# Attention's first batches: a root moved ahead of gathers, a clearing by DMA, spills from two queues, and an earlier order of products

## Chip, cores and metric

One NeuronCore of a Trainium2 chip. The metric is the device time of one launch in microseconds (us), the median of several runs. All computation is float32 (some operands rounded into two parts that are held as `fp32r`).

## What is computed

Eight batches of 512 tokens, width 128. A first mixture of experts is added to x, then attention with 16 heads of 8, then the second mixture, then two low-rank feed-forward layers around a causal attention. The change lies in the first attention stage, the beginning of it:

```python
x = x + 0.5 * _L0_ffn_ref(_layernorm(x), ...)      # top-2 of 8 experts; its rows are gathered per token
x = x + _L0_attn_ref(_layernorm(x), ...)           # the stage of this document
...
def _L0_attn_ref(x, w_qkv, w_out, b_out):
    q, k, v = (x @ w_qkv), split into 16 heads of 8
    q, k = rope(q), rope(k)                        # x * cos + rotate_half(x) * sin
    scores = q k^T / sqrt(8)
    return softmax(scores) v @ w_out + b_out
```

## The kernel before, in words

The kernel runs three stages one after the other: the first experts (`sort_stage`), attention (`heads_stage`) and a tail. Each engine has an instruction stream of its own, written out by hand; they meet only at semaphores. Nothing is reordered, so what stands behind a waiting instruction in its stream waits too.

`heads_stage` is a software pipeline over batches. `unrolled` calls an `iteration(t)` for t = -4 to 9, and `t.after(n)` is batch t + n (or nothing, where there is none). In iteration t: batch t+4 is fetched (`norm.load` on SP, `norm.gather` on POOL: 8 indirect DMAs of the experts' rows for the four tiles of a batch), batch t+3 is combined, its statistics are made and it is normalised, batch t+2 (`ahead`) is transposed and multiplied with the weights of q and k, batch t+1 (`nxt`) gets V and row maxima, batch t (`now`) its scores, exponentials and values.

The normalisation (class `Norm`, L70 to L110): VectorE makes statistics (`gather_statistics` L71, `aggregate` L81, which signals `var_done`), POOL makes 1/sqrt of the variance (`root`, L88 and L91, signals `rstd_done`), VectorE normalises (`normalise`, L100), TensorE transposes (`transpose`, L110). `Combined.combine_first` (L2439) and `combine_second` (L2449) add the experts' rows of a batch on VectorE; the first needs all eight gathers of that batch.

Within an iteration TensorE, ScalarE (ACT) and VectorE walk 64 steps k, 0 to 63. A dictionary gives the step of each piece of side work: V (product with the weights of v, L1191), XT (transposition of batch `ahead`, L110), Q, QR, K, KR (four products: q, q rotated, k, k rotated, L1117), TURN (turning the row maxima, L1112). `USUAL` is the order from t = 0 on, `FIRST` that of iterations -2 and -1. VectorE multiplies the products with cos and sin one step later (`by_cos` L1349 at Q+1 and K+1, `by_sin` L1353 at QR+1 and KR+1). POOL's `rope` adds them (L1004), ACT rounds (`hi`, L1310, four steps after QR and KR), POOL subtracts (`lo`, L1006).

`hi` and `lo` of q and k are written to DRAM (`spill`, L914: ten DMAs of 128 KB for a batch, two halves `par` of the partitions, parts hi and lo for q, hi, lo and hi for k) and read back in another layout (`expand`, L929: for each quarter of the heads four DMAs of 64 KB into `qx`, four into `kx`, and two rows of zeros, L936). SP issues all of them, and waits in between until the spills of the batch have landed. `qx` and `kx` are double buffers; the rows from MAX_ROW (32) on, of each half of 64, must be finite: VectorE clears those of `qx[0]` (L1402), POOL those of `qx[1]` (L1034).

Row maxima (L1105 on TensorE, L1342 on VectorE) come in 32 pairs of heads and tiles for each batch; those of batch 0 numbered 0 to 15 fall into iteration -1 (one at each odd step up to 31), 16 to 31 into iteration 0 beside the scores (L1086). A quarter of the expansion serves eight of them. Three PSUM buffers form the ring for maxima and scores. In iteration -1, VectorE's order by step is: a maximum at each odd step, `combine_first` of batch 2 at 18 and 20, `combine_second` at 22 and 23, statistics at 30 and 32, normalisation at 36.

The negated maxima go from PSUM to `neg_max` on ACT (L1282) and by DMA into a row of `qx` (`place_max`, L901). ACT writes V to `vx` (L1289) and the transposed batch to `xt` (L1304), and takes exponentials (L1264).

Of the kernel before, what the change touches and what calls it, by code (L numbers as in the profile page):

```python
# [18 lines left out]
P = 128  # L19
# [716 lines left out]
def heads_stage(nc, name, src, whole_src, dst, const, w, r, slots, w_route, r_next, slots_next, down, split_w):  # L736
# [21 lines left out]
             -1: dict(V=1, XT=3, Q=6, QR=9, K=21, KR=24, TURN=(18,) + (None,) * 3)}  # L758
# [8 lines left out]
    with ExitStack() as ctx:  # L767
# [126 lines left out]
        with nc.Block(no_gpsimd_drain=True) as block:  # L894
            @block.sync
            def _(sp):
# [7 lines left out]
                def spill(at):  # L904


                    for n in range(2):
# [4 lines left out]
                        for part, source in enumerate((hi[n], lo[n], hi[n])[:2 + n]):  # L912
                            for par in range(2):
                                sp.dma_start(spilled[at.par, n, par, part].rearrange("d s t -> (d s) t"),  # L914
                                             source[64 * par:64 * par + 64, :].bitcast(F32)).then_inc(spill_done[at.par], 16)

                def expand(at, q):
                    if isinstance(at.u, int) and at.u == 0:

                        sp.wait_ge(set_up, 1)  # L920
                    if isinstance(at.u, int) and at.u == 1:
                        sp.wait_ge(q_filled, 2)
                    slots = slice(2 * q, 2 * q + 2)
                    for n, wide in ((0, qx), (1, kx)):
                        for par in range(2):
# [17 lines left out]
                def iteration(t):  # L943
# [38 lines left out]
                    if at := t.after(3):  # L982
                        if at.u != 1:
                            keep(at)
                        if at.u == 2:
                            keep(t.after(2))
                    if at := t.after(1):
                        place_max(at, 0)
# [9 lines left out]
            def _(pool):  # L998
# [10 lines left out]
                def iteration(t):  # L1009
# [11 lines left out]
                    if at and at.u == 1:  # L1021
# [3 lines left out]
                        norm.gather(pool, t.after(4), (0, 1, 2, 3))  # L1025
                    if at := t.after(3):
                        norm.root(pool, at)
                    if (at := t.after(4)) and at.u == 1:
                        norm.gather(pool, at, (2, 3))
                    if t.u == -2:  # L1030
                        pool.wait_ge(norm.rstd_done, 2)
                        for low in range(2):
                            row = 64 * low + MAX_ROW
                            nc.gpsimd.memset(qx[1][row:row + 32, :, :].bitcast(F32), 0.0).then_inc(q_filled, 1)  # L1034
                            pool.wait_ge(q_filled, low + 1)
# [25 lines left out]
            def _(pe):  # L1061
# [29 lines left out]
                def score_for_max(at, n):  # L1091

                    slot, tile = n // NT, n % NT
                    if n == 0 and at.u < 2:
# [3 lines left out]
                        if at.u:  # L1098
                            pe.wait_ge(q_filled, 2)
# [19 lines left out]
                def iteration(t):  # L1119
                    past, prev, now, nxt, ahead = [t.after(n) for n in range(-2, 3)]  # L1120
                    V, XT, Q, QR, K, KR, TURN = steps(t)
                    for k in range(STEPS):
# [100 lines left out]
                        if nxt and k == TURN[0]:  # L1223

                            if ahead:
                                pe.wait_ge(sin_done, ahead.u * 2 + 1)
# [3 lines left out]
                        if ahead and k == K:  # L1230
                            if ahead.u:
                                pe.wait_ge(sin_done, ahead.u * 2 + 1)
                            if nxt:
# [18 lines left out]
            def _(act):  # L1252
                def iteration(t):
                    past, prev, now, nxt, ahead = [t.after(n) for n in range(-2, 3)]
                    V, XT, Q, QR, K, KR, TURN = steps(t)
                    for k in range(STEPS):
# [1298 lines left out]
```

## Time and profile before

| | us |
|---|---|
| median of 3 runs | 1112.28 (1111.14 to 1112.91) |
| the profiled execution | 1110.67 |
| its span in the profile | 1108.8 |
| TensorE busy / VectorE / ScalarE / GpSimd | 849.4 / 794.4 / 578.1 / 394.5 |
| mean granted TensorE clock, share of full | 0.936 |

The attention stage begins at about 192 us of the span. The first maximum is taken at 236.6 us, and the first exponential at 268.1. Times of rows are microseconds from the start of the span. In a row of the timeline: start, duration, engine (PE is TensorE, DVE VectorE, ACT ScalarE, POOL GpSimd, SPq the queue of SyncE), line, operation, what is written and read, how many instructions are merged, and in brackets the idle time before them and what ended it. PEld is TensorE's load of weights.

### The profile page before, as it was taken

What the parts mean: (1) busy time and instruction counts of PE and PEld (TensorE: products, weight loads), DVE (VectorE), ACT (ScalarE), POOL (GpSimd) and SP (SyncE); (2) the same over time, 40 slices, a digit from 0 to 9 for tenths busy, and PEclk for the clock granted to TensorE, in tenths of its full rate; (3) what the DMA queues carried; (4) which work ended last, traced back from release to release, by engine and by line L of the source; (5) the groups of instructions that cost most, each with busy time, mean ns of one, the idle gap of its engine ahead of it and who ended that gap; (6) DMA issues with size and microseconds to landing.
All of it is one profiled execution on the core that took longest, in us unless ns stands there. A gap on an engine that the chain in (4) does not pass through costs nothing. (4 is left out here: it accounts for less than half of the span.)

```text
span 1108.8 us, 18970 instructions
## 1 busy us (share of the span) xinstructions
PE 849.4 (77%) x5072; PEld 485.9 (44%) x5072; DVE 794.4 (72%) x2174; ACT 578.1 (52%) x1138; POOL 394.5 (36%) x443
## 2 busy tenths in 40 slices
PE   3369897233788888888988898878799746699766
PEld 3258786111223333333333333336688523466533
DVE  5766753674788888898988887846766579578554
ACT  1236666501466665666666665674455335455365
POOL 2777300654313252443223130316666411111032
PEclk9999999666799999999999998999999969899899
DMA  8535442253324242342424150422233144221143
GB/s 251 125 101 174 135 128 70 74 132 102 83 66 107 60 121 82 99 104 65 110 51 115 37 129 1 161 59 76 82 90 84 47 140 123 57 58 48 38 116 102
DMA packets 128032, 105.54 MB, mean 95 GB/s; under 512 B 22720, under 2 KB 111296, under 8 KB 127680
## 3 DMA queue, kind: packets, MB, share of 16 engines
q1 hardware_dynamic: 119488, 86.94, 29.0%
q0 software_dynamic: 8448, 17.45, 4.9%
q8 instruction: 44, 0.72, 0.3%
q14 instruction: 52, 0.43, 0.1%
HBM read 58.55 MB, written 45.25 MB: 94 GB/s over the span
## 5 line engine op out<-in xcount | busy, mean ns | idle before, releaser
L1342 DVE TENSOR_REDUCE heads_row_max<-heads_ring_ps 128x2 f32<-128x1024 f32 x256 | 311.2, 1221 | 65.9 <-PE heads_ring_ps L1105 64.8
L1264 ACT ACTIVATE heads_prob<-heads_ring_ps 128x1024 f32<-128x1024 f32 x256 | 257.5, 1023 | 157.7 <-PE heads_ring_ps L1086 154.3
L1105 PE MATMUL heads_ring_ps<-heads_kx,heads_qx 64*128 64x512 f32 x512 | 114.4, 446 | 50.2 <-ACT heads_prob L1264 29.5
L1074 PE MATMUL heads_value_ps<-heads_prob,heads_vx 128*32 128x512 f32 x1024 | 141.5, 625 | 6.1 <-ACT heads_prob L1264 5.9
L1086 PE MATMUL heads_ring_ps<-heads_qx,heads_kx 64*128 64x512 f32 x512 | 126.1, 493 | 19.0 <-DVE heads_row_max L1342 19.0
L1086 PEld LDWEIGHTS heads_ring_ps<-heads_qx,heads_kx 64*128 64x128 f32 x512 | 49.1, 190 | 148.0 <-issue 80.8
L1529 POOL DMA_INDIRECT moe_b_sorted_x<-route_xn,route_at_now x64 | 62.0, 968 | 94.9 <-DVE route_at_now L1667 77.1
L2423 POOL DMA_INDIRECT heads_result<-moe_a_sorted_y,moe_a_tables_back x64 | 61.7, 964 | 89.5 <-POOLq L2484 70.4
L1105 PEld LDWEIGHTS heads_ring_ps<-heads_kx,heads_qx 64*128 64x128 f32 x512 | 51.0, 194 | 84.9 <-issue 42.7
L2222 POOL DMA_INDIRECT moe_b_sorted_y<-heads_before,moe_b_expert_place x72 | 69.0, 959 | 36.1 <-issue 22.2
L1906 POOL DMA_INDIRECT moe_a_sorted_x<-sort_xn,moe_a_tables_at x64 | 63.4, 991 | 28.6 <-issue 18.6
L1004 POOL TENSOR_TENSOR heads_rotated<-heads_by_cos,heads_by_sin 128x512 f32<-128x512 f32 x16 | 20.5, 1282 | 120.7 <-DVE heads_by_sin L1353 120.6
L2277 ACT ACTIVATE heads_x<-heads_ring_ps 128x256 f32<-128x256 f32 x72 | 27.7, 384 | 66.5 <-PE heads_ring_ps L2242 66.3
L2379 DVE TENSOR_TENSOR sort_tile_h<-sort_tile_silu,sort_up_ps 128x256 f32<-128x256 f32 x72 | 30.3, 420 | 41.1 <-ACT sort_tile_silu L2277 40.1
L2265 PE MATMUL heads_ring_ps<-experts_down,heads_xn 128*128 x288 | 49.0, 293 | 8.8 <-DVE heads_before L2326 6.3
L2296 DVE TENSOR_TENSOR heads_x<-heads_x,heads_ring_ps 128x256 f32<-128x256 f32 x72 | 30.2, 419 | 27.4 <-ACT heads_x L2277 26.5
L2277 ACT ACTIVATE sort_tile_silu<-sort_up_ps 128x256 f32<-128x256 f32 x72 | 27.7, 384 | 35.2 <-PE sort_up_ps L2242 34.8
L2265 PEld LDWEIGHTS heads_ring_ps<-experts_down,heads_xn 128*128 128x128 f32 x288 | 38.3, 193 | 16.6 <-issue 15.1
L2265 PE MATMUL sort_y_ps<-experts_down,sort_tile_ht 128*128 x288 | 44.9, 278 | 0.6 <-ACT sort_tile_y L2369 0.6
L2265 PEld LDWEIGHTS sort_y_ps<-experts_down,sort_tile_ht 128*128 128x128 f32 x288 | 37.7, 191 | 1.2 <-issue 0.7
L1074 PEld LDWEIGHTS heads_value_ps<-heads_prob,heads_vx 128*32 128x32 f32 x1024 | 20.4, 109 | 39.4 <-issue 28.2
L2240 PE MATMUL sort_up_ps<-sort_hi,sort_tile_hi 128*128 x72 | 35.5, 493 | 2.8 <-DVE sort_tile_lo L2384 2.8
(349 smaller groups left out, 1824.2 us busy)
## 6 DMA issues: line engine op xcount, KB each, us to landing
heads_qx<-heads_spilled SPq DMA_DIRECT2D x128, 64.0 KB, 2.3
heads_kx<-heads_spilled SPq DMA_DIRECT2D x128, 64.0 KB, 2.4
heads_spilled<-heads_hi SPq DMA_DIRECT2D x48, 128.0 KB
heads_result<-moe_b_sorted_x SPq DMA_DIRECT2D x72, 66.0 KB, 1.9
sort_tile_x<-moe_a_sorted_x SPq DMA_DIRECT2D x72, 64.0 KB, 1.8
moe_a_sorted_y<-sort_tile_y SPq DMA_DIRECT2D x36, 128.0 KB
heads_spilled<-heads_lo SPq DMA_DIRECT2D x32, 128.0 KB
ffn_a_result<-moe_b_sorted_y SPq DMA_DIRECT2D x8, 512.0 KB, 4.2
```

The source lines that it names most:

```text
L1074: last = nc.tensor.matmul(value_ps[32 * j:32 * j + 32, :], vx[at.par][:, c, 4 * g + j, :], prob[2 * (s % 2) + j // 2][:, j % 2, :], start= ...
L1086: last = nc.tensor.matmul(ring_ps[score_turn(at, n) % 3][:, low, :], rows(kx[at.par], head)[:, c * P:(c + 1) * P], rows(qx[at.par], head), ...
L1105: last = nc.tensor.matmul(ring_ps[max_turn(at, n) % 3][:, low, :], rows(qx[at.par], head)[:, tile * P:(tile + 1) * P], rows(kx[at.par], he ...
L1264: nc.scalar.activation(prob[n % 4][:], ring_ps[score_turn(now, n) % 3][:], ACT.Exp, scale=float(DH) ** -0.5).then_inc(exp_done, 1)
L1342: nc.vector.tensor_reduce(row_max[:, q, :, slot % 2, tile], ring_ps[max_turn(at, n) % 3][:], AX_X, ALU.max).then_inc(row_max_done, 1)
L1529: nc.gpsimd.indirect_dma_start(slots["x"], bass.IndirectOffsetOnAxis(ap=w["at_now"][par][:, i, j:j + 1], axis=0), w["xn"][par][:, i, :], N ...
L1906: self.nc.gpsimd.indirect_dma_start(self.slots["x"], bass.IndirectOffsetOnAxis(ap=self.r["at"][:, n, j:j + 1], axis=0), self.xn[n // NT][: ...
L2222: self.nc.gpsimd.indirect_dma_start(self.slots["y"], bass.IndirectOffsetOnAxis(ap=self.place[at.par][:, 0:1], axis=0), self.y[at.par], Non ...
L2240: nc.tensor.matmul(self.up_ps[k], self.hi[k], self.w["hi"][:, one, :], start=True, stop=False)
L2265: last = nc.tensor.matmul(self.y_ps, self.ht[at.par % 2][:, c, :], self.w["down"][:, bass.ds(expert * 2 + c, 1), :], start=(c == 0), stop= ...
L2277: nc.scalar.activation(self.silu[at.par % 2], self.up_ps[at.par % 2][:, 0:HID], ACT.Silu).then_inc(self.silu_done, 1)
L2423: self.nc.gpsimd.indirect_dma_start(self.result[at.par][:, i, j, :], None, self.slots["y"], bass.IndirectOffsetOnAxis(ap=self.r["back"][:, ...
```

## The change

1. POOL: in iteration -1 the root of batch 2 (`t.after(3)`) stands ahead of the eight gathers of batch 3, not behind them.
2. The rows of `qx[1]` are cleared by two DMAs from the cleared rows of `qx[0]`, issued by SP in iteration -3, behind `keep` of batch 0; POOL's two memsets and their waits are gone. `q_filled` counts to 32.
3. For batch 0, SP spills only the half `par = 0`. ACT issues the other five spills (`send_first`), waits for all ten, and issues the eight `kx` expansions of quarters 0 and 1, all ahead of its iteration -1. SP leaves these eight out.
4. `FIRST[-1]`: V, XT and Q all at step 0 (were 1, 3, 6), QR at 3 (9), K at 10 (21), KR at 13 (24). The turn at step 18 so waits for both `by_sin`, and the product at K no longer waits for the negated maximum.

```diff
-             -1: dict(V=1, XT=3, Q=6, QR=9, K=21, KR=24, TURN=(18,) + (None,) * 3)}
+             -1: dict(V=0, XT=0, Q=0, QR=3, K=10, KR=13, TURN=(18,) + (None,) * 3)}
...
                         for part, source in enumerate((hi[n], lo[n], hi[n])[:2 + n]):
-                            for par in range(2):
+                            for par in range(2 if at.u else 1):
...
                 def expand(at, q):
-                    if isinstance(at.u, int) and at.u == 0:
-
-                        sp.wait_ge(set_up, 1)
-                    if isinstance(at.u, int) and at.u == 1:
-                        sp.wait_ge(q_filled, 2)
+                    if at.u == 0:
+
+                        sp.wait_ge(q_filled, 32)
                     slots = slice(2 * q, 2 * q + 2)
                     for n, wide in ((0, qx), (1, kx)):
+                        if n and at.u == 0 and q < 2:
+                            continue
...
+                    if t.u == -3:
+
+                        sp.wait_ge(set_up, 1)
+                        for low in range(2):
+                            row = 64 * low + MAX_ROW
+                            sp.dma_start(qx[1][row:row + 32, :, :].bitcast(F32),
+                                         qx[0][row:row + 32, :, :].bitcast(F32)).then_inc(q_filled, 16)
...
                         rope(at, (1,))
-                        norm.gather(pool, t.after(4), (0, 1, 2, 3))
                     if at := t.after(3):
                         norm.root(pool, at)
+                    if (at := t.after(4)) and at.u == 3:
+                        norm.gather(pool, at, (0, 1, 2, 3))
                     if (at := t.after(4)) and at.u == 1:
                         norm.gather(pool, at, (2, 3))
                     if t.u == -2:
-                        pool.wait_ge(norm.rstd_done, 2)
-                        for low in range(2):
-                            row = 64 * low + MAX_ROW
-                            nc.gpsimd.memset(qx[1][row:row + 32, :, :].bitcast(F32), 0.0).then_inc(q_filled, 1)
-                            pool.wait_ge(q_filled, low + 1)
                         norm.gather(pool, t.after(4), (0, 1))
...
                             if ahead:
-                                pe.wait_ge(sin_done, ahead.u * 2 + 1)
+                                pe.wait_ge(sin_done, ahead.u * 2 + (2 if K < TURN[0] else 1))
...
-                            if nxt:
+                            if nxt and K > TURN[0]:
                                 pe.wait_ge(m_negated, nxt.u * 4 + 1)
...
             def _(act):
+                def send_first():
+
+                    for n in range(2):
+                        act.wait_ge(lo_done, n + 1)
+                        for part, source in enumerate((hi[n], lo[n], hi[n])[:2 + n]):
+                            act.dma_start(spilled[0, n, 1, part].rearrange("d s t -> (d s) t"),
+                                          source[64:P, :].bitcast(F32)).then_inc(spill_done[0], 16)
+                    act.wait_ge(spill_done[0], SPILLS)
+                    for q in range(2):
+                        slots = slice(2 * q, 2 * q + 2)
+                        for par in range(2):
+                            for pair in range(2):
+                                to = 64 * par + 2 * DH * pair
+                                act.dma_start(kx[0][to:to + 2 * DH, slots, :].bitcast(F32),
+                                              spilled[0, 1, par, pair:pair + 2, :, slots, :]
+                                              .rearrange("l d s t -> (l d) s t")).then_inc(expanded[0][q], 16)
+
                 def iteration(t):
                     past, prev, now, nxt, ahead = [t.after(n) for n in range(-2, 3)]
                     V, XT, Q, QR, K, KR, TURN = steps(t)
+                    if nxt and nxt.u == 0:
+                        send_first()
```

## Rows read from the trace of the kernel before

**Rows 1.** The page, part 1: busy us (share of the span) x instructions of each engine.

```profile
PE 849.4 (77%) x5072; PEld 485.9 (44%) x5072; DVE 794.4 (72%) x2174; ACT 578.1 (52%) x1138; POOL 394.5 (36%) x443
```

**Rows 2.** Busy time in stretches: length, each engine (x instructions), granted clock, DMA share, GB/s.

```profile
192.00:282.00 90.00, 26.68 (x76) 11.70 (x78) 57.43 (x93) 22.23 (x15) 53.63 (x50) 0.63 0.37 98
```

**Rows 3.** Waits from 196 to 340 us: us in total, times, longest us.

```profile
DVE heads_xn L100 <- POOL heads_rstd L91: 13.0, 3, 10.1
DVE heads_before L2439 <- DMA heads_result<-moe_a_sorted_y,moe_a_tables_back: 7.0, 2, 5.3
...
PE heads_ring_ps L1105 <- DMA heads_qx<-heads_kx: 17.5, 1, 17.5
```

**Rows 4.** Timeline: POOL's lo, first gather of batch 3, root of batch 2; VectorE's statistics, normalisation.

```profile
266.90 1.27 POOL L1006 TENSOR_TENSOR heads_lo<-heads_rotated,heads_hi 128x512 fp32r<-128x512 f32 x1 [0.73 <-ACT heads_hi L1310]
...
268.32 0.96 POOL L2423 DMA_INDIRECT heads_result<-moe_a_sorted_y,moe_a_tables_back  x1
268.91 0.37 DVE L81 BATCH_NORM_AGGREGATE heads_mv<-heads_stats 128x2 f32<-128x6 f32 x4
...
278.04 0.21 POOL L88 TENSOR_TENSOR heads_var<-heads_mv,eps 128x4 f32<-128x4 f32 x1
...
279.40 1.26 DVE L100 TENSOR_SCALAR heads_xn<-heads_x,heads_mv,heads_rstd 128x128 f32<-128x128 f32 x4 [10.12 <-POOL heads_rstd L91]
```

**Rows 5.** Timeline: combination of batch 1, normalisation beside memsets, by_sin, second gathers, combination of batch 2.

```profile
219.96 2.62 DVE L2439 SCALAR_TENSOR_TENSOR heads_before<-heads_result,moe_a_tables_gate,heads_before 128x128 f32<-128x128 f32 x4
...
227.69 7.28 DVE L100 TENSOR_SCALAR heads_xn<-heads_x,heads_mv,heads_rstd 128x128 f32<-128x128 f32 x4 [1.43 <-POOL heads_rstd L91]
227.72 7.10 POOL L1034 MEMSET heads_qx<- 32x4096 f32 x2
...
245.58 0.69 DVE L1353 TENSOR_TENSOR heads_by_sin<-heads_misc_ps,heads_sin 128x512 f32<-128x512 f32 x1
...
249.75 0.97 POOL L2423 DMA_INDIRECT heads_result<-moe_a_sorted_y,moe_a_tables_back  x1
...
256.11 0.61 DVE L2439 SCALAR_TENSOR_TENSOR heads_before<-heads_result,moe_a_tables_gate,heads_before 128x128 f32<-128x128 f32 x2 [5.32 <-DMA heads_result<-moe_a_sorted_y,moe_a_tables_back]
```

**Rows 6.** DMA issues: written<-read, queue, count, KB each, us from issue to landing.

```profile
heads_kx<-experts_split SPq DMA_DIRECT2D x1, 2048.0 KB, 13.9
```

**Rows 7.** SP's wait for the spills, its first two groups of expansions, and the stretch around them.

```profile
SPq L929 <- DMA heads_spilled<-heads_hi: 1.7, 1, 1.7
...
229.64 1.73 SPq L929 DMA_DIRECT2D heads_qx<-heads_spilled  x4
...
233.27 1.24 SPq L936 DMA_DIRECT2D heads_qx<-heads_kx  x2
...
227.00:230.00 3.00, 0.00 (x0) 0.00 (x0) 2.31 (x2) 0.00 (x0) 2.94 (x2) 0.50 0.62 143
```

**Rows 8.** Timeline: batch 0's last lo, V, first maximum, transposes, xt, a product at the lower clock.

```profile
222.90 1.26 POOL L1006 TENSOR_TENSOR heads_lo<-heads_rotated,heads_hi 128x512 fp32r<-128x512 f32 x1 [0.73 <-ACT heads_hi L1310]
...
236.51 2.07 PE L1191 MATMUL heads_misc_ps<-heads_v,heads_xt 128*128 128x128 f32 x8
...
236.62 1.23 DVE L1342 TENSOR_REDUCE heads_row_max<-heads_ring_ps 128x2 f32<-128x1024 f32 x1 [1.64 <-PE heads_ring_ps L1105]
...
239.26 1.01 PE L110 MATMUL heads_misc_ps<-ident,heads_xn 128*128 128x128 f32 x4
...
240.31 0.59 ACT L1304 COPY heads_xt<-heads_misc_ps 128x512 f32<-128x512 f32 x1 [1.10 <-PE heads_misc_ps L110]
...
250.96 2.08 PE L1117 MATMUL heads_misc_ps<-heads_xt,heads_qk 128*128 128x512 f32 x2
```

**Rows 9.** Timeline: VectorE's maxima once the steady work has begun.

```profile
285.98 1.23 DVE L1342 TENSOR_REDUCE heads_row_max<-heads_ring_ps 128x2 f32<-128x1024 f32 x1 [1.79 <-PE heads_ring_ps L1105]
...
290.48 2.45 DVE L1342 TENSOR_REDUCE heads_row_max<-heads_ring_ps 128x2 f32<-128x1024 f32 x2 [1.79 <-PE heads_ring_ps L1105]
...
294.83 1.23 DVE L1342 TENSOR_REDUCE heads_row_max<-heads_ring_ps 128x2 f32<-128x1024 f32 x1 [0.24 <-PE heads_ring_ps L1105]
```

More of the change, by code:

```diff
@@ L1098, in score_for_max @@
                         if at.u:
-                            pe.wait_ge(q_filled, 2)
+                            pe.wait_ge(q_filled, 32)
                     if n % QUARTER == 0:
```

## Prediction

> **What bounds the kernel now.** The busy shares at the head of the page come first: TensorE 77%, VectorE 72%, no engine full [rows 1]. The busy time by stretch then shows where the hole is: from 192 to 282 us, when attention fills its pipeline for batches 0 to 2, TensorE is busy for 26.7 us of 90 and its mean granted clock is 0.63 [rows 2]. Nothing in that stretch overlaps with later work, so it is a chain of waits. The view of waits names its links [rows 3]: TensorE waits 17.5 us for the rows of the first maxima; VectorE waits 7.0 us for gathered rows of batch 2 (two waits) and 13.0 us for roots of variances, one of them 10.1 us.
>
> The reader should follow one chain through the timeline. VectorE's order is written out: first row maximum (236.62), eight more with batch 1's products between them, `combine_first` of batch 2 (256.11), seven more maxima with the rest of batch 2's combination, its statistics (aggregated by 269.28), its normalisation (279.40), and only then maximum 16 and steady work. Whatever moves the normalisation moves maximum 16 and with it the stage.
>
> **Third root ahead of the gathers.** POOL ends batch 1's `lo` at 268.17, issues eight gathers of batch 3 from 268.32, and reaches the root of batch 2 only at 278.04, 8.8 us after the statistics are there (268.91 + 0.37) [rows 4]. Eight gathers take 9.7 us, 1.22 each. With the root first, POOL is parked on `var_done`; once it comes, 0.1 us to react and 278.04 to 279.40 = 1.36 us for the root: normalisation at statistics + 1.45. Without any other edit it would start near 270.7, 8.7 us earlier. Behind the parked root stand the eight gathers of batch 3 and then those of batch 4; VectorE wants batch 3's at its step 18 of iteration 0. I come back to that slack below.
>
> **Query rows cleared by DMA.** Removed: POOL's two memsets, 7.10 us from 227.72. Beside them VectorE's normalisation of batch 1 (four operations) took 7.28 us; the same four took 1.26 us at 279.40 [rows 4, 5]. That saving is hidden: TensorE transposes batch 1 only after 232 us in both versions. What counts is that batch 2's first four gathers start at 227.8 instead of after the memsets, and end by 232.8. The other four come after batch 1's first rope: 249.75, that is 3.5 us after `by_sin` ended at 246.27, and VectorE could combine 6.4 us after that first gather [rows 5]. Their time now follows `by_sin` alone.
> Added: two DMAs of 512 KB on SP at 207.6, behind `keep(0)` and ahead of a load that nobody needs soon. The nearest row is 2 MB in 13.9 us; half of that is 7 us, so they land by 215 or so, and the queue is next needed for the spills of 220.7. They share DMA engines with batch 1's last gathers, whose reader starts at 219.96 without a wait [rows 5, 6]. I take zero; the bounds are 0 and 2 us.
>
> **ACT issues half of the first spills.** Batch 0's second `lo` ends at 224.16. Before, SP then issued six DMAs of 128 KB one after the other until 227.9 (0.62 each) and waited 1.7 us for them, until 229.64 [rows 7]. Now each queue issues three (1.8 us). The DMA engines were 0.62 busy at SP's pace, so six cost at least 6 x 0.62 x 0.62 = 2.3 us: landed at 224.16 + 2.3 + 1.8 = 228.3, a gain of 1.3 us. (If a second issuer moved nothing faster, it would be 229.6.) SP then issues six for quarter 0 (four of `qx`, two rows of zeros), and ACT eight of `kx`, which at SP's 0.44 each [rows 7] keep ACT until 231.9.
> On this the Trainium skill speaks against the edit: its page "DMA: Bandwidth & Descriptors", section "Rules for kernel authors", says that spreading DMAs over several issuing engines doesn't help bandwidth, since all run on the same 16 DMA engines, and only saves issue time. The share of 0.62 leaves room for no more than 1.6 times the pace, so row and rule agree in direction; by the rule taken strictly the sum loses the 1.3 us, by the row it keeps them.
> What an issue costs on ACT no row shows. Bounds: nothing (the queue takes it over at once), and POOL's 1.22 us for an indirect one. I take SP's 0.62 and 0.44, since it is the same transfer. Queued behind `send_first` on ACT is the copy of V, and behind that all of TensorE's work. That is the new wait.
>
> **V, XT, Q at step 0.** TensorE now makes V of batch 0 at once when batch 0's products are read (about 220 to 222 us, when it idles), and must then wait for ACT's copy before it may transpose batch 1, get `xt` and make the first product, all ahead of the first maximum. From 231.9: copy 0.1 + 0.59, transposes 0.1 + 1.01, copy 0.1 + 0.59, product 0.1 + 2.08 (its time at the lower clock level, 1.2 GHz, where TensorE sits after idling; half of it at the upper), and 0.84 us from the start of the first score to the first maximum, as before [rows 8]: 237.4, or 236.4. Before it was 236.62. **The first maximum comes 0.8 us later**, though its data land some 2 us earlier. What is bought is that V, the transposes and the first product no longer stand between maxima, and `K=10, KR=13` puts the second pair of products ahead of `combine_first` instead of behind it.
>
> **From the first maximum to the combination.** Nine maxima at 1.2 (two in a row take 2.45 [rows 9]) = 10.8; four products on VectorE at 0.6 (0.69 alone, they overlap a little) = 2.4; each `by_sin` waits for a product that is made after `by_cos` (0.3 us at the upper level, 1.2 at the lower, and 0.2 for the maximum behind it): 0.8 to 2.8, I take 1.9. Sum 237.4 + 10.8 + 2.4 + 1.9 = 252.5. The other limit is POOL: `by_sin` ends at about 242.2, + 3.5 + 6.4 = 252.1. The two are level; I take 252.7, against 256.11: 3.4 us. From there to the end of the statistics it was 13.2 us, with two product operations (1.2) and, as an estimate from the 2.08 us that a product takes at the lower level, 0.7 for a maximum that stands behind one; now 11.3. Statistics at 264.0, normalisation at 265.45 against 279.40: **13.95 us**.
>
> **What is late next.** Batch 3's gathers now start at 265.6; by the old spacing they are usable 8 x 1.25 + 1.7 us later, at 277.3. VectorE starts maximum 16 at 266.5 and reached `combine_first` 15.6 us after it before, which was at a clock of 1.2 GHz for half of that: 4.5 us for two maxima (285.98 to 290.48), against 1.45 each later [rows 9]. So it comes at 279.3 to 282.1: slack 2 us at least. Batch 1's spills, expansions and second `lo` (now about 254) have over 5 us of slack. If TensorE, without the idle time it had there, gets the upper level sooner, up to 4 x 0.7 = 2.8 us come on top; I count 0.55 of it, as in this stretch it fell to the lower level even while it worked on and off. Total 14.5 us. The profiled execution took 1110.67 us (span 1108.8), 1.6 below the median of 1112.28; 14.5 off gives 1096.2 there and 1097.8 for the median.
>
> **Rivals.**
> - **ACT pays for its issues** what POOL pays. Eleven of them lie on the path (three of 128 KB, eight of 64 KB): 3 x 0.6 + 8 x 0.78 = 8.0 us later throughout. Gain 6.5, time 1105.8. For it: no row of an ACT issue. Against: it is a plain transfer, as SP's.
> - **Slower than before.** The same mechanism further on: the queue of ACT stalls it on each issue. With X us each the loss is 11X - 5.5; it eats 14.5 from X = 1.8. At 2.4, twice POOL's, the first maximum is 21 us late: 1118.8.
> - **Given back.** The steady loop, or the gathers of batches 3 and 4 behind the parked root, need the time that the stall gave them, so that batch 3's combination waits: no gain, 1112. For it: the slack is only 2 us; against: a full return needs the gathers 16 us later than worked out.
> - **More.** ACT issues at half of SP's prices (2.7 us off the first maximum, and off POOL's limit with it) and the upper clock level from maximum 16 (2.8): 18 us, 1094.3.
>
> **How the numbers follow.** Forecast 0.66 (its own range 1094.8 to 1101.5: clearing 0 to 2 us, spills 0 to 1.3, clock -1 to 2.8, later clock phases 1 to 2 either way). ACT pays 0.14; more 0.10; given back 0.05; slower 0.05. The range takes in the forecast, "more" and most of "ACT pays": 1094.0 to 1105.0. About 0.2% (2.2 us) is what a measurement of this kernel can tell from no change: faster by more 0.90, within 0.05, slower 0.05.
>
> **What would show it.** Right: the 10.1 us wait of normalisation for the root is gone (1.4 remain); first maximum within 1 us of 237.4, with TensorE's wait there ended by ACT's copies and not by a DMA; `combine_first` of batch 2 at 252 to 254 us; maximum 16 at 266 to 268; the gap kept at 700 us. ACT's issues: a gap between its last `hi` and its copy of V that ends at 232 if SP's prices hold, and at 240 if POOL's. Wrong: a wait of `combine_first` for batch 3's gathers, or steady stretches longer than before.

## Result

| | before | changed |
|---|---|---|
| median of 20 executions each | 1120.69 us | 1107.79 us |
| lowest, highest | 1109.66, 1125.52 | 1101.94, 1112.83 |
| profiled execution / its span | 1110.67 / 1108.8 | 1106.68 / 1104.9 |
| its mean granted TensorE clock | 0.936 | 0.920 |

The ratio is 0.9902, 95% interval 0.988 to 0.9923: 0.8 to 1.2% faster, where 1.3% (14.5 us) was forecast. The time itself lies above the range of 1094 to 1105. The kernel before took 1112.28 us in the three executions shown ahead of the prediction and 1120.69 in all twenty. Four of the executions behind the table of experiments lie over 1.5% above the fastest of their kernel and count as slow: the ratios leave them out and the means keep them (no_root would have 1107.2 and act_q0_late 1104.1 without).

Through the first batches the changed kernel's timeline (core 0) answers to [rows 4, 5, 7, 8]:

```profile
223.85 0.45 SPq L914 DMA_DIRECT2D heads_spilled<-heads_hi  x1
223.85 0.48 ACTq L1261 DMA_DIRECT2D heads_spilled<-heads_hi  x1
...
227.35 1.26 DVE L100 TENSOR_SCALAR heads_xn<-heads_x,heads_mv,heads_rstd 128x128 f32<-128x128 f32 x4 [1.43 <-POOL heads_rstd L91]
...
228.22 1.74 SPq L929 DMA_DIRECT2D heads_qx<-heads_spilled  x4
228.23 3.70 ACTq L1269 DMA_DIRECT2D heads_kx<-heads_spilled  x8
...
230.00 1.19 SPq L936 DMA_DIRECT2D heads_qx<-heads_kx  x2
...
231.97 0.58 ACT L1311 COPY heads_vx<-heads_misc_ps 128x512 f32<-128x512 f32 x1 [9.48 <-issue]
...
234.39 2.07 PE L1120 MATMUL heads_misc_ps<-heads_xt,heads_qk 128*128 128x512 f32 x2 [0.67 <-ACT heads_xt L1326]
...
236.62 1.22 PE L1108 MATMUL heads_ring_ps<-heads_kx,heads_qx 64*128 64x512 f32 x4 [0.15 <-DMA heads_qx<-heads_kx]
...
237.45 1.23 DVE L1364 TENSOR_REDUCE heads_row_max<-heads_ring_ps 128x2 f32<-128x1024 f32 x1 [8.83 <-PE heads_ring_ps L1108]
...
262.76 0.38 DVE L81 BATCH_NORM_AGGREGATE heads_mv<-heads_stats 128x2 f32<-128x6 f32 x4
263.22 0.20 POOL L88 TENSOR_TENSOR heads_var<-heads_mv,eps 128x4 f32<-128x4 f32 x1 [9.52 <-DVE heads_mv L81]
...
264.57 1.26 DVE L100 TENSOR_SCALAR heads_xn<-heads_x,heads_mv,heads_rstd 128x128 f32<-128x128 f32 x4 [1.44 <-POOL heads_rstd L91]
...
265.61 2.35 DVE L1364 TENSOR_REDUCE heads_row_max<-heads_ring_ps 128x2 f32<-128x1024 f32 x2
```

Normalisation waits 1.44 us for the root instead of 10.12; POOL, parked for 9.52 us, costs nothing. ACT issues at SP's prices (eight in 3.70 us), and its copy of V starts at 231.97. Maximum 16 is at 265.61, against 280.43. The stage begins 0.7 us earlier here (191.84 against 192.54), so times are compared from there below: the **early part**, from ACT's first cast of `k_rest` to maximum 16, is 87.9 us before and 73.8 after, **14.1 less**. The waits of VectorE from 196 to 340 us, which answer to [rows 3], and TensorE's:

```profile
DVE heads_xn L100 <- POOL heads_rstd L91: 4.3, 3, 1.5
...
DVE heads_before L2461 <- DMA heads_result<-moe_a_sorted_y,moe_a_tables_back: 2.0, 2, 1.7
...
PE heads_misc_ps L110 <- ACT heads_vx L1311: 11.7, 1, 11.7
```

In the stretches of the changed kernel's profile the hole of [rows 2] ends sooner: steady work begins at 265.61 in place of 280.43, so the same 90 us hold more of it. The last third shows a lower clock (0.90) than before (0.94, last line):

```profile
192.00:282.00 90.00, 43.57 (x141) 16.73 (x141) 61.36 (x103) 29.95 (x25) 50.47 (x52) 0.59 0.51 125
282.00:700.00 418.00, 367.83 (x2300) 144.75 (x2298) 356.96 (x636) 266.11 (x337) 125.14 (x128) 0.98 0.31 83
700.00:1104.00 404.00, 316.11 (x1755) 213.96 (x1755) 248.94 (x961) 192.97 (x475) 132.12 (x157) 0.90 0.28 82
```

```profile
700.00:1108.80 408.80, 315.99 (x1842) 214.48 (x1840) 261.80 (x980) 202.84 (x487) 137.38 (x163) 0.94 0.29 87
```

VectorE's writes of `y` show where the lead went in these two executions. The first is 14.2 us earlier (from the stage's start) than before, the fifth 13.9, the sixth 11.4, the seventh 14.6, the eighth 6.2, and the end 3.2. An iteration takes 58.6 us in both kernels, or 61 and more when the clock falls in it; and from 725 to 740 us, with TensorE 84% busy, the changed kernel was granted 0.60 (first line), where the kernel before had 1.00 in a stretch that ends as far from its last `y` (second line):

```profile
725.00:740.00 15.00, 12.59 (x63) 4.80 (x60) 3.31 (x17) 8.66 (x15) 1.03 (x1) 0.60 0.12 29
```

```profile
732.00:747.00 15.00, 10.96 (x80) 4.77 (x77) 5.70 (x28) 11.10 (x18) 1.03 (x1) 1.00 0.18 42
```

### The profile page after: what moved, and what is told of

It is laid out like the page before. It is cut to its first block and busy times, and to the rows that moved or that the text cites. A ratio compares the mean times of both kernels' runs of the same rounds, so it can differ in the third digit from the quotient of the medians.

```text
span 1104.9 us, 18968 instructions
## 1 busy us (share of the span) xinstructions
PE 865.4 (78%) x5072; PEld 491.6 (44%) x5072; DVE 787.5 (71%) x2174; ACT 577.6 (52%) x1138; POOL 387.5 (35%) x441
## 5 line engine op out<-in xcount | busy, mean ns | idle before, releaser
L1077 PE MATMUL heads_value_ps<-heads_prob,heads_vx 128*32 128x512 f32 x1024 | 147.3, 649 | 5.0 <-ACT heads_prob L1286 4.8
L1089 PE MATMUL heads_ring_ps<-heads_qx,heads_kx 64*128 64x512 f32 x512 | 129.0, 505 | 9.0 <-DVE heads_row_max L1364 7.3
L2287 PEld LDWEIGHTS heads_ring_ps<-experts_down,heads_xn 128*128 128x128 f32 x288 | 39.0, 196 | 16.7 <-issue 14.6
```

The costliest lines, as they stand in the source:

```text
L1077: last = nc.tensor.matmul(value_ps[32 * j:32 * j + 32, :], vx[at.par][:, c, 4 * g + j, :], prob[2 * (s % 2) + j // 2][:, j % 2, :], start= ...
L1089: last = nc.tensor.matmul(ring_ps[score_turn(at, n) % 3][:, low, :], rows(kx[at.par], head)[:, c * P:(c + 1) * P], rows(qx[at.par], head), ...
L2287: last = nc.tensor.matmul(self.y_ps, self.ht[at.par % 2][:, c, :], self.w["down"][:, bass.ds(expert * 2 + c, 1), :], start=(c == 0), stop= ...
```

## Experiments

Times are from the stage's start; "first" is the first maximum, "16" maximum 16 (the early part), "mean" that of all executions. The kernel before: first 44.1, 16 at 87.9, mean 1119.4 of 89 executions beside these runs (standard deviation 4.6). Intervals are those of the ratio to the kernel before; errors are standard errors. "First" and "16" come from one profile of each row. The changed kernel's three profiles differ by 1.4 us in "first" and 2.7 in "16", so smaller differences between two rows are not shown by these alone.

| run | first | 16 | ratio | mean (count) |
|---|---|---|---|---|
| changed kernel | 45.6 | 73.8 | 0.988 to 0.992 | |
| again | 46.9 | 76.5 | 0.983 to 0.993 | 1106.5 (32, with the changed kernel and again_2) |
| again_2 | 47.0 | 75.3 | 0.980 to 0.990 | |
| root_only | 44.4 | 80.7 | 0.989 to 0.996 | 1109.5 (12) |
| no_root | 46.3 | 74.9 | 0.982 to 0.996 | 1109.1 (6) |
| order_only | 47.5 | 77.2 | 0.989 to 0.996 | 1109.0 (11) |
| no_order | 46.3 | 81.5 | 0.987 to 0.995 | 1109.0 (7) |
| memsets_back | 47.6 | 77.2 | 0.984 to 0.994 | 1107.9 (6) |
| no_act | 44.6 | 74.3 | 0.980 to 0.992 | 1103.5 (6) |
| no_act_late | 44.3 | 74.8 | 0.983 to 0.995 | 1106.4 (6) |
| between | 45.6 | 75.2 | 0.985 to 0.993 | 1106.2 (6) |
| act_q0 | 45.5 | 73.7 | 0.985 to 0.994 | 1107.2 (6) |
| act_q0_late | 45.0 | 75.2 | 0.980 to 0.991 | 1105.6 (6) |
| spills_only | 43.7 | 71.9 | 0.981 to 0.991 | 1103.2 (12, with spills_only_2) |
| spills_only_2 | 43.7 | 73.3 | 0.980 to 0.990 | |
| pause | 54.8 | 83.0 | 0.994 to 1.000 | 1115.8 (12) |
| before_again | 44.5 | 87.9 | 0.998 to 1.006 | 1121.4 (10) |

### Which execution was shown

> The changed kernel itself, once more. Early part is what I call the time from the start of the attention stage (ACT's first cast of k_rest) to maximum 16 on VectorE: 87.9 us before (192.53 to 280.43), 73.8 after (191.83 to 265.61). Theory A (the clock takes it back): the early part is again within 0.5 us of 73.8, and what the run as a whole takes goes with TensorE's mean granted clock, which differs from run to run; the ratio lies in 0.985 to 0.993. Theory B (a structural give-back: the new order makes later iterations longer): the iterations after the first maximum 16 are longer in the same places as in the first profile of the changed kernel (2.4 us in the one that ends near 640 us, some 5 us between 700 and 755 us).

> The kernel before, profiled once more. Its first profile had a mean granted clock of 0.936; of 17 later executions beside the first four runs only one reached 0.932, their mean is 0.919, and their times rise by about 6 us for each 0.01 that the clock is lower (mean 1119.5). Theory A: the profile shown ahead of the prediction was a lucky execution. Then this one has a clock near 0.92, lasts 1114 to 1124 us, and its early part is that of the first (87.9 us) or up to 2 us longer, as the changed kernel's was 73.8 and 76.5. Theory B: the first profile is typical in the early part and only the later stages differ: 87.9 within 0.5.

The kernel before took 1116.6 us at a clock of 0.920 when profiled again, with the same early part as at first (87.92 and 87.89). Its 89 executions go from 1109.1 to 1129.3 us. The 17 with a clock of 0.925 or more average 1114.4, the 26 with 0.915 or less 1122.7 (correlation -0.76), and none reaches the 0.936 of the profile ahead of the prediction. Only 13 of 89 lie below 1113 us, where all three that were shown did. So the profile shown was not typical, as theory A has it (the equal early part, which theory B asked for, fits both), and with it the base of the prediction falls: 1112.28 was 7 us below what this kernel takes. If each execution falls below 1113 us with a chance of 13 in 89, three of three do so once in some 320 cases; so these three probably share something more than luck, and what that is stays open.

The changed kernel's early part moves as well: 73.8, 76.5 (again) and 75.3 (again_2). In the second of these profiles, an iteration that took 61.0 us in the first took 63.6, and the last before the final `y`, 55.6, took 47.2. The place of the longer iterations changes from profile to profile, which speaks against theory B.

### Does the gain reach the end?

```diff
+                    if t.u == -4:
+                        for k in range(50):
+                            nc.gpsimd.memset(pause[0][:], 0.0).then_inc(paused, 1)
+                            pool.wait_ge(paused, k + 1)
                     if (at := t.after(4)) and at.u not in (2, 3):
```

> The changed kernel with fifty small memsets on POOL (128 x 16, each with a wait for the one before) ahead of batch 0's gathers: a pure delay D of the stage's start, some 5 to 10 us, to be read from the time of the first gather. Theory A, time gained or lost in the first batches passes to the end whole: early part 73.8 to 76.5 + D, and the mean of all executions is 1107.1 + D, within 2 us. Theory B, the steady part gives back: the mean rises by less than D by 3 us or more.

The delay is D = 8.45 us (in the timeline of this kernel the first gather starts 9.23 us after the stage, not 0.78):

```profile
191.49 8.36 POOL L1022 MEMSET heads_pause<- 128x16 f32 x50 [69.40 <-POOLq L2511]
...
200.72 1.07 POOL L2450 DMA_INDIRECT heads_result<-moe_a_sorted_y,moe_a_tables_back  x1 [0.87 <-POOL heads_pause L1022]
```

The mean is 1115.8, 9.3 us above the changed kernel's 1106.5, with an error of 1.5. Time lost in the first batches comes out whole within that error, and so does time gained: the early part is 12.7 us shorter on the average of three profiles (75.2), and the mean of the executions 12.9 (error 0.8). No loss on the way to the end shows in the means; two single executions can't show it. Two kernels below don't fit as well: root_only and no_order have early parts only 7.2 and 6.4 us shorter than before, but means 9.9 and 10.4 us lower (errors 1.3 and 0.8). Why is open, so the parts are priced below by the early part alone.

### Root and order

```diff
                         rope(at, (1,))
-                        norm.gather(pool, t.after(4), (0, 1, 2, 3))
                     if at := t.after(3):
                         norm.root(pool, at)
+                    if (at := t.after(4)) and at.u == 3:
+                        norm.gather(pool, at, (0, 1, 2, 3))
```

> Kernel before with the root of batch 2 ahead of the gathers of batch 3, and nothing else. By the prediction's step, normalisation comes 1.45 us after the statistics: early part 87.9 - 8.7 = 79.2 us, 0.8% off the whole if it is kept. Theory A: the whole follows within the noise of the clock, 0.989 to 0.996. Theory B, with the give-back tied to the gathers being later than VectorE: little is given back here, since they start 3 us after where they were, so 0.991 to 0.993 and combination of batch 3 waits for them.

> The changed kernel with the gathers of batch 3 ahead of the root of batch 2 again. In its trace POOL's lo of batch 1 now ends at 253.7 us and the statistics come at 263.1. Eight gathers at 1.22 us fit almost between them: POOL would be free at 263.6. So the moved root is worth 0.5 us here and not 8.7: early part 74.3 us. If instead the prediction's reading of the root as the largest single gain holds in the changed kernel too, the early part is 80 us or more. The whole: within 0.3% of the changed kernel by the first, 0.6% slower by the second.

root_only is this edit in the kernel before, no_root its reverse in the changed kernel. Alone it gains 7.2 us of the early part (8.7 expected); the normalisation comes 1.44 us after the statistics, as reckoned, and those came 1.5 us later than before. Taken out of the changed kernel it costs nothing that shows beside 73.8 to 76.5: POOL's eight gathers there run from 254.9 to 264.6, and statistics are there at 264.2. In no_root's timeline:

```profile
254.90 0.96 POOL L2444 DMA_INDIRECT heads_result<-moe_a_sorted_y,moe_a_tables_back  x1
...
263.66 0.94 POOL L2444 DMA_INDIRECT heads_result<-moe_a_sorted_y,moe_a_tables_back  x1 [0.30 <-issue]
264.61 0.22 POOL L88 TENSOR_TENSOR heads_var<-heads_mv,eps 128x4 f32<-128x4 f32 x1
...
263.81 0.36 DVE L81 BATCH_NORM_AGGREGATE heads_mv<-heads_stats 128x2 f32<-128x6 f32 x4
265.98 1.26 DVE L100 TENSOR_SCALAR heads_xn<-heads_x,heads_mv,heads_rstd 128x128 f32<-128x128 f32 x4 [1.80 <-POOL heads_rstd L91]
```

The wait is 1.80 us in place of 1.44.

```diff
-             -1: dict(V=0, XT=0, Q=0, QR=3, K=10, KR=13, TURN=(18,) + (None,) * 3)}
+             -1: dict(V=1, XT=3, Q=6, QR=9, K=21, KR=24, TURN=(18,) + (None,) * 3)}
```

> Kernel before with only the new steps of iteration -1 (V, XT, Q at 0, QR 3, K 10, KR 13) and their waits. POOL's memsets still slow the normalisation of batch 1 (7.28 us, it ends at 42.4 us after the stage's start), and its transposition now stands ahead of the first maximum: first maximum at 47.1 (44.1 before). Batch 1's lo then ends well ahead of the statistics, so eight gathers of batch 3 delay the root by 0.5 us only: early part 75.7 us (+1 or 2 for a lower clock), so that the order alone gives 12 of the 14 us. The rival, by the plain sum of parts (14 less 8.7 for the root): early part 83 us or more.

> The changed kernel with the old steps in iteration -1. The first maximum needs only data and one copy less: some 41 to 42 us after the stage's start. The second pair of products lies behind combine_first again, so the statistics come about 13.2 us after it (11.2 in the changed kernel) and lo of batch 1 after them; the root waits in front of the gathers: early part 76.9 us (+1 or 2 for a lower clock). The parts then give more together than each alone would make one think of the other's absence: root alone 8.7, order alone 12, both 14.

no_order is this edit in the changed kernel; order_only the new steps and their two waits in the kernel before. The order alone gives 10.7 us of the early part (12 expected), all but 2 of the 12.7, and without it 5 to 8 us are gone again. In the changed kernel it lets `lo` of batch 1 end 9 us before the statistics, and so clears POOL's queue ahead of the root. In no_order the first maximum did not come at 41 or 42 but at 46.3: TensorE waited 18.4 us for the rows. That accounts for most of the early part's miss (81.5, expected 76.9), and was the first sign that the DMA step was wrong.

### Clearing

```diff
-                        sp.wait_ge(set_up, 1)
-                        for low in range(2):
-                            row = 64 * low + MAX_ROW
-                            sp.dma_start(qx[1][...], qx[0][...]).then_inc(q_filled, 16)
...
+                            nc.gpsimd.memset(qx[1][row:row + 32, :, :].bitcast(F32), 0.0).then_inc(q_filled, 1)
```

> The changed kernel with POOL's two memsets in place of the DMAs that clear the query rows. The prediction called the slow normalisation of batch 1 beside the memsets (7.28 us against 1.26) hidden. In the new order it isn't: it ends 42.4 us after the stage's start, and transposes, xt and the first product stand ahead of the first maximum: first maximum at 47.3 (45.6 to 46.9 in the changed kernel), early part 75.5 to 77.5. On the other side batch 2's gathers start at 43 and leave the DMA engines to the expansions. If the clearing by DMA is worth the memsets' 7.1 us, the early part is 80 or more.

The first maximum comes at 47.6, the early part is 77.2: the memsets lie on the path in the new order through VectorE's normalisation, 7.27 us beside them, behind which the transposes, `xt` and the first product follow without another wait for data. The early part is 2 us longer than the changed kernel's average, in a single profile (0.7 to 3.4 us beside its three).

```profile
228.26 7.27 DVE L100 TENSOR_SCALAR heads_xn<-heads_x,heads_mv,heads_rstd 128x128 f32<-128x128 f32 x4 [1.43 <-POOL heads_rstd L91]
...
228.28 7.10 POOL L1037 MEMSET heads_qx<- 32x4096 f32 x2
...
240.28 1.23 DVE L1364 TENSOR_REDUCE heads_row_max<-heads_ring_ps 128x2 f32<-128x1024 f32 x1 [4.75 <-PE heads_ring_ps L1108]
```

### Two queues

```diff
-                            for par in range(2 if at.u else 1):
+                            for par in range(2):
...
-                        if n and at.u == 0 and q < 2:
-                            continue
...
-                    if nxt and nxt.u == 0:
-                        send_first()
```

> The changed kernel with all of batch 0's spills and expansions on SP again. By my account ACT's sending holds up the copy of V, and with it the transposes, xt and the first product, until 232 us, so that the first maximum waits for these (237.45 us) and not for data. With SP alone the copy of V comes before 223 us, and the data land as before, about 235.1 on this time base: first maximum at 235.9, early part 72.3 us, 1.5 us less than with ACT's help. The rival, that ACT's sending brings what its name promises: first maximum later than 237.5, early part 75 us or more.

In no_act ACT copies V at 222.56 and TensorE is ready at 232.8, but waits for SP's data until 235.88: first maximum at 44.6, 1 to 2.4 us earlier than with ACT's help. The early part, 74.3, didn't follow to the 72.3 that was expected: it lies among the changed kernel's three. Blocking of ACT isn't the reason for the earlier first maximum, as the next kernel shows. It places ACT's copies between its issues, in three parts (spills of q; spills of k, the wait and quarter 0; quarter 1):

```diff
-                    if nxt and nxt.u == 0:
-                        send_first()
...
+                        if nxt and nxt.u == 0 and k == 1:
+                            send_first(0)
                         if nxt and k - 1 == V:
...
+                            send_first(1)
                         if prev and k == BACK + 1:
...
+                            send_first(2)
                         for n, at_step in ((0, QR + 4), (1, KR + 4)):
```

> The changed kernel with ACT's own work placed between its DMA issues: spills of q, copy of V, spills of k, expansions of quarter 0, copy to xt, expansions of quarter 1. TensorE can then transpose batch 1 while the spills land. First maximum at 41 us after the stage's start (45.6 and 46.9 in the changed kernel), when the data are there; all that follows moves with it, as POOL's second gathers hang on by_sin: early part 69.8 us (+1 or 2 for a lower clock), 4 us less than the changed kernel. Whole: ratio to before 0.984 to 0.988. If ACT's blocking was no real bound, the first maximum stays at 45 us or more.

TensorE is ready 3.6 us sooner, and the first maximum stays at 45.6 (41 expected; early part 75.2, expected 69.8), with 3.8 us of waiting for the DMAs of quarter 0. So ACT's blocking was no bound; the transfers are. The repeat of the changed kernel (`again`, second line) shows it too: TensorE waits 1.40 us for them where the first profile had 0.15.

```profile
235.25 1.22 PE L1108 MATMUL heads_ring_ps<-heads_kx,heads_qx 64*128 64x512 f32 x4 [3.79 <-DMA heads_qx<-heads_kx]
```

```profile
238.24 1.22 PE L1108 MATMUL heads_ring_ps<-heads_kx,heads_qx 64*128 64x512 f32 x4 [1.40 <-DMA heads_qx<-heads_kx]
```

The stretch in which quarter 0 is read back, in the changed kernel, and the same stretch of the kernel before:

```profile
228.80:232.80 4.00, 0.20 (x1) 0.20 (x2) 0.00 (x0) 0.58 (x1) 2.87 (x3) 0.50 0.91 168
232.80:236.80 4.00, 3.17 (x8) 1.23 (x9) 0.00 (x0) 0.58 (x1) 0.00 (x0) 0.50 1.07 188
```

```profile
230.00:234.00 4.00, 0.00 (x0) 0.00 (x0) 4.00 (x4) 0.00 (x0) 3.94 (x2) 0.50 0.55 124
```

From two queues the share is about 1 for 8 us. (It goes above 1, to 1.21 in single microseconds, so it adds up transfers that overlap and doesn't say that the engines can move no more.) In act_q0 quarter 1's four `kx` expansions go back to SP; in act_q0_late and no_act_late POOL holds batch 2's gathers until TensorE has made the product of the first maximum (`max_done`):

```diff
-                        if n and at.u == 0 and q < 2:
+                        if n and at.u == 0 and q < 1:
...
-                    for q in {0: (), 1: (0,), 2: (1,)}[n]:
+                    for q in {0: (), 1: (0,), 2: ()}[n]:
...
                     if t.u == -2:
+                        pool.wait_ge(max_done, 1)
                         norm.gather(pool, t.after(4), (0, 1))
```

> As the kernel with ACT's copies between its issues, but ACT issues only quarter 0's four expansions of kx; quarter 1's stay on SP. In that kernel TensorE was ready at 41.0 us after the stage's start and waited 3.8 us for the DMAs of quarter 0; from 38 to 45 us the DMA engines' busy share was 1.0 and more, at 150 to 200 GB/s. Theory A: quarter 1's transfers, put into the same engines before quarter 0 has landed, delay it. Then the data land at 42 and the first maximum is at 42 to 43, early part 72 us. Theory B: the gathers of batch 2 beside them (POOL, from 35.7 us) do it: first maximum still at 44.5 or more.

> The one before, with batch 2's first four gathers held back until the first maximum is made. Theory A (quarter 1's transfers were the delay): as the one before, first maximum at 42 to 43, early part 72 to 73. Theory B (the gathers): first maximum 2 us earlier than in the one before, at 42 to 42.5, early part 70 to 72.

> All spills and expansions on SP, and batch 2's first four gathers held back until the first maximum. With the gathers beside them the first maximum came at 44.64; the kernel before had it at 44.1 without them. Theory B: 44.0. Theory A: nothing changes, 44.6. Early part 73.5 to 74.5 in both; whole as without ACT's help, 0.983 to 0.988.

The first maximum is at 45.5 in act_q0, as theory B had it, but at 45.0 in act_q0_late, where B said 42 to 42.5; with SP alone the gathers cost 0.3. So the gathers aren't it. Theory A isn't tested by this: quarter 1's transfers are not gone in act_q0, they come from SP, and as SP has four issues fewer for quarter 0 it reaches them sooner. The last kernel keeps ACT's spills and gives SP all expansions:

```diff
-                        if n and at.u == 0 and q < 2:
-                            continue
...
-                    if n == 1:
-                        act.wait_ge(spill_done[0], SPILLS)
-                    for q in {0: (), 1: (0,), 2: (1,)}[n]:
+                    for q in ():
```

> ACT issues only its five spills (with the copy of V between them); all expansions are on SP again. From one queue (no ACT at all) the expansions ran at a DMA share of 0.5 to 0.7 and 120 to 200 GB/s; from two queues at once at a share of 1.0 to 1.1 and no more than 120 to 240 GB/s, and the data landed no sooner. The spills on the other hand moved 330 GB/s from two queues against 205 from one. Theory A: two queues help the spills (0.7 us) and hurt the expansions (1 us): first maximum at 43.6 to 44.1 after the stage's start, the earliest of all kernels with the new order (44.64 without ACT, 45.45 and 45.6 with ACT's expansions). Theory B: it isn't the second queue but batch 2's gathers beside the expansions: first maximum at 45 or more.

> The kernel with spills from two queues and expansions from one, once more, as its first six executions (mean 1103.9, from 1095 to 1111) don't settle whether it beats the changed kernel (mean 1107.1 of 26). By the first maximum (43.7 against 45.6 and 46.9 us) it should be 2 to 3 us faster: mean of all executions at the end 1104 to 1105.5, early part 72 to 74. If the earlier first maximum is lost again, 1107.

First at 43.7 twice, the earliest of all (beside it, no_act lies at 44.6 and act_q0 at 45.5). In its stretch the DMA engines are 0.66 busy and move 180 GB/s with the gathers beside:

```profile
229.50:233.50 4.00, 2.92 (x6) 0.94 (x5) 0.00 (x0) 0.59 (x1) 2.75 (x3) 0.50 0.66 180
```

So two queues help the spills (some 320 GB/s against 205, landed 1.1 us sooner than in no_act). With the expansions, act_q0 differs from this kernel only in that ACT issues quarter 0's four of `kx`, and its first maximum is 1.8 us later (one profile; repeats of one kernel differed by up to 1.4). The lines show SP's first issues for quarter 1 and TensorE's wait for quarter 0, then the stretch from the first expansion to that product: act_q0, then spills_only.

```profile
231.46 2.47 SPq L929 DMA_DIRECT2D heads_qx<-heads_spilled  x4
...
236.65 1.22 PE L1108 MATMUL heads_ring_ps<-heads_kx,heads_qx 64*128 64x512 f32 x4 [3.59 <-DMA heads_qx<-heads_kx]
...
228.45:236.65 8.20, 3.16 (x7) 1.24 (x7) 0.40 (x1) 0.59 (x1) 3.24 (x4) 0.50 0.92 158
```

```profile
233.73 1.97 SPq L927 DMA_DIRECT2D heads_qx<-heads_spilled  x4
...
235.41 1.22 PE L1106 MATMUL heads_ring_ps<-heads_kx,heads_qx 64*128 64x512 f32 x4 [2.32 <-DMA heads_qx<-heads_kx]
...
228.87:235.41 6.54, 3.16 (x6) 1.25 (x7) 0.23 (x1) 0.59 (x1) 3.08 (x4) 0.50 0.49 132
```

With one queue quarter 1's first issue stands 1.7 us ahead of the product, with two 5.2 us. Until the product, 158 GB/s over 8.20 us make 1.30 MB in act_q0, and 132 over 6.54 make 0.86 in spills_only: the engines moved more in each microsecond from two queues, and some 0.43 MB more in all, nearly the 0.52 MB of quarter 1. What the bytes fit is that quarter 1's transfers took time from quarter 0's, theory A in another form; that two queues slow each other besides isn't excluded. A kernel in which SP holds quarter 1 back until quarter 0 has landed would tell, and none was run.

The early part of spills_only is 71.9 and 73.3 (mean 2.6 us less than the changed kernel's), its mean 1103.2, 3.4 below with an error of 1.7: the best version found, likely but not surely ahead of the changed kernel.

## The prediction, point by point

- **Right:** the chain. `combine_first` at 251.97 (252.7 worked out), statistics ready 263.14 (264.0), normalisation 264.57 (265.45), maximum 16 at 265.61 (266.5), where 0.7 of each difference is the stage's earlier start. The 13.95 us were 14.1 in this profile, but 12.7 on average. The first maximum was 0.7 us late from the stage's start, which cost nothing here, as POOL's gathers, the other limit that was called level, set `combine_first` (0.29 us of wait). The queue behind the parked root had the slack it was given.
- **Right:** ACT issues at SP's prices; the rivals that rested on dearer issues fell, as did the slower and the given-back one.
- **Wrong, the step that put the time outside the range:** "1.6 below the median of 1112.28; 14.5 off gives 1096.2 there and 1097.8 for the median". The gain was subtracted from executions at the low end of a spread of 20 us. From 1119.4 the same 14.5 would have given 1104.9. The profile carried the hint, a clock of 0.936, but only beside other executions does it read as high; the range had 1 to 2 us for "later clock phases" where single executions differ by 4.6 (standard deviation).
- **Wrong term:** the clock's 0.55 us of extra gain. In two of three profiles of the changed kernel the early part was longer by 1.5 and 2.7 us.
- **Wrong step, hidden by another:** "landed at 228.3", then "its data land some 2 us earlier". The spills did land at 228.2, but from the stage's start that is 0.7 us sooner and not 1.3. The 0.62 was read from 227 to 230 us, where issuing ends at 227.84; while SP was sending, from 226.54 to 227.54, the share was 0.88 at 207 GB/s. The expansions of quarter 0 took until 236.6, 0.8 us later than before, or 1.5 from the stage's start. They were moved together with quarter 1's, which both queues now began sooner. The first maximum was still at 237.45 (0.7 us late, from the stage's start), as TensorE's own work came out level with the late data (0.15 us of wait there, 1.40 and 1.64 in the two repeats), and I took the wrong one of the two as the bound. By the Trainium skill ("DMA: Bandwidth & Descriptors", "Rules for kernel authors") issuing from several engines doesn't help bandwidth and only saves issue time. The GB/s of the spills rose all the same, from 199 to 215 up to 311 to 338, and the rows allow the rule's second half as the reason: SP's issues of 128 KB each 0.62 us make 211 GB/s (an estimate), so one queue moved what it could issue.
- **Misleading, though the sum held:** 8.7 us for the root. Stated for the root alone, it is 7.2 there and about 0 beside the new order; each of the two edits clears the same wait.
- **Half right:** the clearing was costed at nothing; in the new order it is worth some 2 us (one profile), since the slow normalisation stands ahead of the transposes.

## What to carry to other kernels

Before subtracting a gain from a time, ask how executions of the same kernel spread, and whether the profile's granted clock is typical; a shift of the start comes out whole in the mean and vanishes between two single executions. Edits that clear one wait from two sides don't add: price each in the presence of the others. When half of a queue's issues move to a second one, what stands behind them in the first starts sooner too, and can take the engines' time from what is waited for. A bound that comes out level with another has to be checked on its own.

## What the runs showed of the hardware

The busy share of the DMA engines is no measure of the room left in them. Reading 64 KB pieces back from DRAM, two queues showed shares of 0.9 to 1.2 in single microseconds while they moved 120 to 250 GB/s, one queue 0.4 to 0.75 with 115 to 200. For writes of 128 KB to DRAM two queues reached 311 to 338 GB/s, one 199 to 215, at shares of about 0.95 and 0.9. Why reads and writes differ was not tried. Beside a GpSimd memset of 7.1 us, four VectorE operations of 128x128 took 7.27 us together, and 1.26 without it. TensorE's granted clock differs between executions of one program (0.908 to 0.936 for the kernel before), and the time goes with it, about 6 us for 0.01 (correlation -0.76 over 89 executions).
